# A post-norm attention and FFN layer: one set of gated values and one mask moved to GpSimd, ScalarE's roundings and sums moved ahead of each exponential

## The diff under test

Three things are moved, and nothing is added or dropped. The gated values of batch 0 go from VectorE (after `gates(0)` in step 0) to GpSimd, after its fourth rotation. The mask of batch 1 goes from VectorE (after `keys(1)` in step 5) to GpSimd, after its sixth rotation and ahead of `gu_low(2)`. On ScalarE each step's rounding (`high`) or sum (`low_sum`) now stands in front of that step's exponential; before, it stood behind it. The exponential of batch 1's gate and the copy of its importances stay behind the exponential.

```diff
--- before.py
+++ after.py
@@ -307,6 +307,12 @@
             for j in range(2):
                 ops.tensor_scalar(vblk[:, b, :, j, 0:HD], v4, gatem[:, b, j:j + 1], None, ALU.mult).then_inc(s_vblk, 1)
 
+        def mask(engine, ops, b):
+
+            engine.wait_ge(s_row, 1)
+            engine.wait_ge(s_sel, b + 1)
+            ops.tensor_scalar(maskT[:, b, :], row[:, :], sel[:, b, POS_AT:POS_AT + 1], MASKED, ALU.is_lt, ALU.mult).then_inc(s_maskT, 1)
+
         def down_bank(g):
             return bank[4 + g % 4]
 
@@ -420,12 +426,15 @@
             pool.wait_ge(s_half, 1)
             for g in range(G):
                 rope(g)
+                if g == NT - 1:
+                    values(pool, nc.gpsimd, 0)
                 if g == NT:
                     gu_low(0)
                     for c in range(NT):
                         pick(c)
                     gu_low(1)
                 if g == NT + 1:
+                    mask(pool, nc.gpsimd, 1)
                     gu_low(2)
                 if g == NT + 2:
                     gu_low(3)
@@ -563,16 +572,6 @@
                         act.wait_ge(s_wo, g - 1)
                     act.activation(oT[:, g % 2, :, :], oT_bank[:, 0:D].rearrange("p (c t) -> p c t", c=DC),
                                    ACT.Copy).then_inc(s_oT, 1)
-                if step < NHT:
-
-                    act.wait_ge(s_sh, step + 1)
-                    if step >= 3:
-                        act.wait_ge(s_prTp, step - 2)
-                    act.activation(pr[:, step % 3, :], sh[:, step % 3, :], ACT.Exp).then_inc(s_pr, 1)
-                if step == KEYS_AT:
-                    gate_exp(1)
-                if step == 0:
-                    take_imp(1)
                 if step < GU_PIECES:
                     if step == 0:
                         act.wait_ge(l_gu, 16)
@@ -583,6 +582,16 @@
                     high(dw_hi, dw, step - GU_PIECES, DW_PIECES, s_dw_hi)
                 if step in SUMS_AT:
                     low_sum(SUMS_AT.index(step))
+                if step < NHT:
+
+                    act.wait_ge(s_sh, step + 1)
+                    if step >= 3:
+                        act.wait_ge(s_prTp, step - 2)
+                    act.activation(pr[:, step % 3, :], sh[:, step % 3, :], ACT.Exp).then_inc(s_pr, 1)
+                if step == KEYS_AT:
+                    gate_exp(1)
+                if step == 0:
+                    take_imp(1)
                 g = x1T_at(step)
                 if g is not None:
                     act.wait_ge(s_x1Tp, g + 1)
@@ -653,12 +662,6 @@
                 v.tensor_tensor(krep[:, b, :, :, :], kc.unsqueeze(2).to_broadcast(rep),
                                 ks[:, b, :, :].unsqueeze(2).to_broadcast(rep), ALU.add).then_inc(s_krep, 1)
 
-            def mask(b):
-
-                if b == 0:
-                    dve.wait_ge(s_row, 1)
-                v.tensor_scalar(maskT[:, b, :], row[:, :], sel[:, b, POS_AT:POS_AT + 1], MASKED, ALU.is_lt, ALU.mult).then_inc(s_maskT, 1)
-
             def gates(b):
 
                 dve.wait_ge(s_eg, b + 1)
@@ -712,14 +715,13 @@
                     pick(c - 1)
             pick(NT - 1)
             keys(0)
-            mask(0)
+            mask(dve, v, 0)
             key_blocks(0)
 
 
             def prepare(step):
                 if step == 0:
                     gates(0)
-                    values(dve, v, 0)
                 elif step == 2:
                     keep_own(1)
                     rank_of(1, 0)
@@ -766,7 +768,6 @@
                 prepare(step)
                 if step == KEYS_AT - 1:
                     keys(1)
-                    mask(1)
                 g = tile_at(step, LN_LAG)
                 if g is not None:
 
```

## The program it belongs to

```python
# x: (2, 512, 256); 16 heads of 16, 4 key/value heads, top 64 tokens of each batch are the keys
imp = (gelu(x @ W1 + b1) @ W2 + b2)[..., 0]
idx = sort(top_k(imp, 64)); x_sel = x[idx]
k, v = split(x_sel @ Wkv); k = rope(k, idx); q = rope(x @ Wq, pos)
scores = q @ k.T * SCALE
scores = where(idx > pos, NEG, scores)           # the mask
attn = softmax(scores) * sigmoid(imp[idx])       # the gate of each key
x = layernorm(x + (attn @ v) @ Wo)
g = (x @ gate_w.T) * gate_s; u = (x @ up_w.T) * up_s      # 704 wide
x = layernorm(x + ((silu(g) * u) @ down_w.T) * down_s)
```

## The kernel as it stood

| | us |
|---|---|
| median of 3 executions (110.78 to 111.05) | 110.79 |
| the profiled execution, its own time | 110.6 |
| its span in the trace | 108.8 |
| PE busy in the span | 98.8 |
| VectorE / ScalarE / GpSimd busy | 77.7 / 67.4 / 68.1 |
| PE busy in 17 to 27 us of the span (steps 0 to 2) | 9.10 of 10 |
| PE busy in 27 to 40 us | 12.68 of 13 |
| PE busy in 40 to 60 us | 18.74 of 20 |
| PE busy in 60 to 69 us (last attention steps) | 9.00 of 9 |
| ScalarE busy in 17 to 27 us / 27 to 40 us | 6.98 / 9.55 |
| GpSimd busy in 27 to 40 us / 40 to 60 us | 10.86 / 13.85 |
| gated values of batch 1 on GpSimd, 2 instructions of 128x64 | 0.89 |
| the normalization's scaling on GpSimd, 128x256, 2 operations (line 379) | 0.56 |

### One profiled run, no edit

The page is one execution under the profiler, slowest core; times in us unless marked ns, Lnnn a source line. Parts: engine busy times, 40 slices in busy tenths (PEclk is TensorE's granted clock), DMA queues, the critical chain, the costliest instruction groups (busy, mean ns, idle before and its releaser), DMA issues.

```text
span 108.8 us, 2101 instructions
## 1 busy us (share of the span) xinstructions
PE 98.8 (91%) x657; PEld 79.0 (73%) x657; DVE 77.7 (71%) x188; ACT 67.4 (62%) x145; POOL 68.1 (63%) x108
## 2 busy tenths in 40 slices
PE   5969999996998998899999999999989999999910
PEld 2336997674886766577787889978868787899900
DVE  1078929799989999777877886175744684588882
ACT  5017466579839576776695556837475537786870
POOL 7200999998499988989505050506985444599830
PEclk9999999999999999999999999999999999999998
DMA  2999994000000000000000000000000000000334
GB/s 70 261 336 395 407 383 196 6 6 0 3 0 0 9 3 0 0 0 6 0 0 0 0 0 6 0 0 0 0 0 9 0 0 0 0 9 0 118 123 145
DMA packets 3899, 6.78 MB, mean 62 GB/s; under 512 B 1328, under 2 KB 2736, under 8 KB 3632
## 3 DMA queue, kind: packets, MB, share of 16 engines
q1 hardware_dynamic: 3744, 6.43, 16.7%
q10 hardware_dynamic: 144, 0.20, 0.8%
HBM read 5.59 MB, written 1.05 MB: 61 GB/s over the span
## 4 chain that ended last, share of the span: by engine, by line
PE 62%; DVE 13%; POOL 6%; ACT 6%; issue 5%; DMA 5%; POOLq 0%; DVEq 0%; ACTq 0%
PE bank L994 9%; PE bank L978 6%; PE twins L1040 6%; PE bank L901 6%; PE twins L1051 5%; DMA xT_mem<-xT_dram 5%; PE bank L1051 5%; PE bank L912 5%; PE bank L1020 4%; PE twins L967 4%; PE bank L1040 4%; PE twins L964 2%; PE bank L941 2%; PE twins L875 2%; DVE sh L761 2%
## 5 line engine op out<-in xcount | busy, mean ns | idle before, releaser
L290 DVE SCALAR_TENSOR_TENSOR sh<-twins,early,pr 128x512 f32<-128x512 f32 (+1 forms) x12 | 9.0, 750 | 11.2 <-ACT pr L491 11.2
L994 PE MATMUL bank<-vblk,prT 128*128 128x34 f32 x128 | 15.8, 268 | 0.0
L994 PEld LDWEIGHTS bank<-vblk,prT 128*128 128x128 f32 x128 | 15.6, 192 | 0.2
L491 ACT ACTIVATE pr<-twins,early 128x512 f32<-128x512 f32 (+1 forms) x12 | 8.2, 684 | 9.5 <-PE twins L1051 9.5
L571 ACT ACTIVATE pr<-sh 128x512 f32<-128x512 f32 x16 | 10.1, 628 | 5.1 <-DVE sh L761 5.1
L400 POOL TENSOR_TENSOR hid_lo<-sh,hid_hi 128x512 fp32r<-128x512 f32 x7 | 9.0, 1291 | 6.1 <-ACT hid_hi L497 6.0
L1040 PE MATMUL twins<-xT_hi,gu_hi 128*128 128x512 f32 x44 | 12.7, 406 | 0.0
L757 DVE TENSOR_REDUCE nmax<-twins 128x8 f32<-128x512 f32 x16 | 10.9, 682 | 2.1 <-PE twins L967 2.1
L1051 PE MATMUL twins<-xT_lo,gu_hi 128*128 128x512 f32 x44 | 12.0, 391 | 0.0
L557 ACT ACTIVATE prT<-bank 128x512 f32<-128x512 f32 x16 | 9.5, 593 | 3.6 <-PE bank L978 3.5
L761 DVE TENSOR_TENSOR sh<-twins,nmax 128x512 f32<-128x512 f32 x16 | 11.1, 692 | 0.5
(11 more groups left out here) (132 smaller groups left out, 247.9 us busy)
## 6 DMA issues: line engine op xcount, KB each, us to landing
ffn_mem<-gu_dram SPq DMA_DIRECT2D x1, 1408.0 KB, 8.9
xT_mem<-xT_dram SPq DMA_DIRECT2D x2, 512.0 KB, 6.0
xT_mem<-x_dram SPq DMA_DIRECT2D x1, 1024.0 KB, 7.0
out_dram<-ffn_mem SPq DMA_DIRECT2D x8, 128.0 KB, 1.7
ffn_mem<-dw_dram SPq DMA_DIRECT2D x1, 768.0 KB, 10.0
wqkv<-wqkv_dram SPq DMA_DIRECT2D x1, 384.0 KB, 6.0
wo<-wo_dram SPq DMA_DIRECT2D x1, 256.0 KB, 6.8
early<-early_dram ACTq DMA_DIRECT2D x1, 199.0 KB, 2.9
```

The lines of the kernel that those rows point to most:

```text
L290: nc.vector.scalar_tensor_tensor(out=hidf[0:rows, n % 3, :], in0=up, scalar=us[0:rows, i:i + 1], in1=sil[0:rows, n % 2, :], op0=ALU.mult, ...
L994: last = mm(pv_bank[:, at:at + 2 * (HD + 1)], prT[:, k % 3, j, :], vblk[:, g // NT, kv, :, :], start=True, stop=True)
```

## Timing with the edit

New time over old: 0.9946, so faster.

The changed kernel took 110.27 us (median of 9 executions, 110.04 to 110.63), the kernel before, run beside it, 111.0 us. The ratio is 0.9946, with a 95% interval of 0.9933 to 0.9959. By the ratio that is 0.6 us faster. The forecast was 1.2 us faster, with a range of 108.9 to 110.5 us.

What follows compares the result with a forecast made beforehand. TensorE was taken to bound the attention steps, almost without gaps from 45 us on. Gains of 0.3, 0.2, 0.2 and 0.8 us at earlier gaps sum to 1.5 us; less 0.3 us for GpSimd, 109.6 us, range 108.9 to 110.5.

Steps and rivals of the forecast that it cites:

- GpSimd's queue was put at 0.3 us: GpSimd almost full until its batch 1 values, needed by batch 1's first weighting near 50 us: could cost 0.3 us.
- Four waits of TensorE, worth 1.5 us: TensorE's gaps before 45 us, in steps 0 to 2 and 6 to 8, behind ScalarE or VectorE: 1.5 us gained.
- a ScalarE copy in the first steps: Steps 0 to 2: TensorE waits 0.83 us for a ScalarE copy; 0.3 us of it gained, as ScalarE is nearly full.
- three later waits: Steps 6 to 8: TensorE gaps of 0.32, 0.25 and 0.95 us, given gains of 0.2, 0.2 and 0.8 us.
- the exponential of step 1 would start no earlier: ScalarE, first steps: the rounding and the last query tile's copies still stand before that exponential, so its start gains nothing.
- Behind them all moves forward unchanged: After TensorE's four gaps, all later work was to come earlier by the full 1.5 us, before GpSimd's cost.
- The mask was put at 1.2 to 2.5 us: Batch 1's mask on GpSimd, four times as wide as a 0.64 us compare: estimated at 1.2 to 2.5 us.
- a burden on VectorE that the moves lift: VectorE loses 1.40 us of gated values in steps 0 to 2; the 1.51 us mask made it late in steps 6 to 8.
- the term that the prediction put at nothing: Batch 0's values on GpSimd: an extra 0.9 us that falls into its waits for the ranks and costs nothing.
- The strongest way to the other side: Mask of 2.5 us delays GpSimd's batch 1 values; TensorE and ScalarE's sums wait: 111.5 us; chance of slower 0.07.

## Afterwards

### Why the prediction was wrong: GpSimd's queue was put at 0.3 us, and its late values cost 1.2 us

The forecast was 109.6 us (1.2 us faster). The kernel came out at 110.27 us, a ratio of 0.9946 (0.9933 to 0.9959), so the direction was right and the size was half. The time lies in the forecast range of 108.9 to 110.5 us because two errors partly cancelled: the gain at the four waits was 2.44 us and not 1.5, and the losses behind it, read from the trace, were 1.9 us and not 0.3.

**The main cause.** The mask took 2.02 us on GpSimd and pushed back the gated values of batch 1 in the same queue, while TensorE wanted them 1.6 us earlier than before. With those values moved ahead in GpSimd's queue and nothing else changed, the kernel took 109.08 us, a ratio of 0.9835 (0.9818 to 0.9851): a further 0.011 of 110.8, or 1.2 us.

**Four waits of TensorE, worth 1.5 us: right, and too small.** The prediction gave 0.3 us to a ScalarE copy in the first steps and 0.2, 0.2 and 0.8 us to three later waits. All four shrank or went. Measured from the same early product, TensorE was 0.64 us ahead at the first and 2.44 us ahead at the last, the second output projection. The order on ScalarE is enough for this: with that order alone, and values and mask still on VectorE, the kernel took 108.79 us, a ratio of 0.9818 (0.9798 to 0.9838), which is 2.0 us faster, and its second output projection was 2.42 us ahead. With the two moves alone it was 1.34 us ahead. In the first steps the prediction was right that the exponential of step 1 would start no earlier (24.73 us with the order alone, 24.67 before). What it left out is that the rounding behind that exponential no longer stood before the copy that TensorE waited for; the copy came 0.63 us earlier.

**"Behind them all moves forward unchanged", less 0.3 us for GpSimd: this is the step that failed.** The numbers for this sum were there in the trace before. The values ended at 49.82 us and the weighting began at 52.00, a slack of 2.2 us. The mask was put at 1.2 to 2.5 us, and it took 2.02. A TensorE that is 1.5 us early wants the values at 50.5; values pushed back by 1.2 to 2.5 us end at 51.0 to 52.3. That is a wait of 0.5 to 1.8 us, and 0.3 lies below it. In the trace the values ended 1.38 us later than before, with the later start of the trace taken out, TensorE's lead drops by 0.93 us at this one place (1.63 to 0.70 us), and the weighting starts 0.10 us behind the values. It starts 0.10 us behind them as well with the moves alone, with ScalarE's order alone, and with the gates one step later, however far ahead TensorE was. With the two moves alone and ScalarE's old order the kernel took 110.15 us, a ratio of 0.993 (0.9913 to 0.9947), so ScalarE's order, worth 2.0 us by itself, added nothing to the moves: GpSimd's queue sets the time of this stretch.

**A second loss, not foreseen: a small VectorE instruction met a long GpSimd one.** VectorE's 128x2 gate instruction for batch 1 took 1.76 us, not 0.23, as GpSimd's later queue now has a 1.69 us subtraction at that moment, and it ended 0.03 us after that subtraction. With the moves alone it started 0.43 us behind the subtraction, took 1.29 us and again ended 0.03 us after it. TensorE's lead drops by 0.75 us behind it (2.44 to 1.69). It did not set the time of the changed kernel: with the gates one step later, and at 0.23 us, TensorE came earlier and then waited 1.62 us for the values, and no execution was shorter than 110.12 us. With the values early as well the time was 108.57 us (ratio 0.9812, 0.9782 to 0.9842), against 0.9835 (0.9818 to 0.9851) with the values early alone. The intervals overlap, so the size of this loss is read from traces alone, and its share of the time stays open. The Trainium skill says, in "SBUF — State Buffer", section "Who interferes with whom", that a tensor_scalar of VectorE in a two-port mode and a GpSimd instruction contend for one port pair, which the first to issue holds for its whole length. The traces agree for the mask on VectorE: 0.48 us when it starts 0.14 us ahead of the subtraction, which then takes 1.87 us and not 1.68, and 1.51 or 1.84 us when its record starts behind the subtraction's. For the gate they agree in the length and the end (1.76 us beside the subtraction, 0.23 us away from it or at its end), but its record starts 0.04 us ahead of the subtraction's, so these records do not show which of the two was issued first.

**Beside ScalarE's new order the moves cost time.** With ScalarE's old order they gained 0.8 us (ratio 0.993). The prediction counted the 1.51 us mask and the 1.40 us of values as a burden on VectorE that the moves lift. The 1.51 us was mostly a meeting of two instructions. With ScalarE's new order alone the mask slipped ahead of the subtraction and took 0.48 us where it was. The moves together made that kernel 1.4 us slower (ratio 0.9818 to 0.9946). Moving batch 0's values alone made it 0.9 us slower: with them on GpSimd, the mask left on VectorE and ScalarE's new order, the kernel took 109.75 us (0.99, 0.9883 to 0.9916). GpSimd's subtraction then started 0.27 us earlier, the mask came 0.13 us behind it and took 1.84 us, and TensorE waited 0.23, 0.48 and 0.18 us where it had not waited. So the term that the prediction put at nothing, batch 0's values on GpSimd, did not delay batch 1's values (they were ready 0.47 us earlier than before), but it changed which instruction met which. In the first steps that move gave nothing beside the new order: TensorE waits 0.25 us for the same ScalarE copy with and without it.

**The strongest way to the other side** was a mask of 2.5 us, a wait over a microsecond longer than the gain, and 111.5 us. Its mechanism is the one that acted, at 2.02 us and with a wait smaller than the gain, so the kernel stayed faster.

### What to carry to other kernels

When a change speeds up one engine and lengthens another's queue, write down for each hand-over between them when the data will be ready and when it will be wanted, both after the change: the gain shortens the slack as much as the added work does. Before moving an instruction because it is long, look at what runs beside it, as the same mask took 0.48 us when it started 0.14 us ahead of a long GpSimd subtraction and 1.84 us when it started 0.13 us behind it. Where one engine does work for several readers in order, the order of that queue is the first thing to change: placing two instructions of 0.44 us ahead of a 1.8 us subtraction and a normalization was worth 1.2 us here.

### What the runs showed of the hardware

- A compare and multiply of 128x512, fp32 to bf16, took 2.02 us on GpSimd in each of its runs, and 0.48 to 0.55 us on VectorE beside GpSimd's rotations, about four times less. The Trainium skill, in "GPSIMD Engine Reference", section "4.1 Engine selection", calls GpSimd roughly line-rate for elementwise work (add, mul, max) with one input; for this compare and multiply the measurement says otherwise. On the same engine a scaling of 128x256 with two operations took 0.56 us.
- VectorE's mask ended 0.27 to 0.30 us after the GpSimd instruction that it met, in all of its eleven records, whether it took 0.48 or 1.84 us. About 0.3 us is therefore what the mask itself needs (an estimate from these ends); the rest of its recorded length is waiting.
- Two instructions of 128x64 took 0.89 us on GpSimd and 1.40 us on VectorE beside GpSimd's rotations.
- A VectorE tensor_scalar of 256 elements in all (128x2) can take 1.76 us when a GpSimd subtraction of 1.69 us runs.
- The kernel with the gates one step later, whose trace has a wait of 1.62 us on TensorE, took 110.12 us in one execution and 113.13 in another, with mean granted clocks of 0.985 and 0.969. No trace shows where the clock fell in the long ones, or that the wait is the cause.
